# A graph network kernel: ELU computed on transposed features, a projection through two PSUM banks, and query spreading and key requests reordered

**Trace summary.** How to read it: one execution, slowest core, us unless ns; L and a number is a source line. 1 busy time by engine, 2 the same in 40 slices (tenths; PEclk the granted TensorE clock), 3 DMA queues, 4 the chain that set the end, 5 groups by cost and what they waited for, 6 DMA issues and landing times.

```text
span 1747.2 us, 27255 instructions
## 1 busy us (share of the span) xinstructions
PE 1544.5 (88%) x6490; PEld 901.4 (52%) x6494; DVE 998.5 (57%) x2491; ACT 183.2 (10%) x360; POOL 1054.2 (60%) x1190
## 2 busy tenths in 40 slices
PE   3787969999987997999879988876899999899997
PEld 1343635555547554666545544443555556455553
DVE  8899653454540888888867776551443543222332
ACT  0210111111110111011100011112011111000000
POOL 2682546665535778887167655432677775377674
PEclk9897989999995999889989999886699999899999
DMA  6322049887740113111178866552113113489897
GB/s 229 120 98 82 37 167 338 285 264 241 233 133 3 46 48 101 30 38 38 37 254 277 268 224 208 181 158 70 20 47 110 47 38 56 163 305 299 286 301 268
DMA packets 86645, 268.61 MB, mean 154 GB/s; under 512 B 31867, under 2 KB 32242, under 8 KB 86582
## 3 DMA queue, kind: packets, MB, share of 16 engines
q0 software_dynamic: 51840, 199.49, 37.1%
q1 hardware_dynamic: 34742, 68.32, 10.9%
HBM read 236.18 MB, written 31.57 MB: 153 GB/s over the span
## 4 chain that ended last, share of the span: by engine, by line
PE 61%; POOL 15%; issue 8%; DMA 7%; DVE 7%; ACT 1%; DVEq 1%; SPq 0%; POOLq 0%; PEldq 0%; ACTq 0%
PE ps L1121 14%; PE ps L1161 11%; PE ps L1092 11%; POOL ring L438 10%; PE ps L1163 6%; PE ps L1164 5%; PE ps L1007 3%; PE ps L1034 3%; DMA ring<-rows,idxr 2%; PE ps L1037 2%; DVE stage L666 2%; PE ps L1050 2%; POOL ring L411 2%; DMA ring<-rows,idx 1%; DMA ring<-rows,idxs 1%
## 5 line engine op out<-in xcount | busy, mean ns | idle before, releaser
L1121 PE MATMUL ps<-wreg,hT 128*128 128x384 f32 x1440 | 486.4, 500 | 7.5 <-PEq L1114 6.6
L438 POOL DMA_INDIRECT ring<-keys,idxr x360 | 383.9, 1066 | 167.0 <-issue 110.2
L411 POOL DMA_INDIRECT ring<-rows,idxr x304 | 300.1, 987 | 218.9 <-PE ps L1161 82.6
L1121 PEld LDWEIGHTS ps<-wreg,hT 128*128 128x128 f32 x1440 | 280.5, 196 | 202.2 <-issue 22.8
L1161 PE MATMUL ps<-ring,zw 128*128 x664 | 240.4, 523 | 26.6 <-DVE zw L911 26.5
L1092 PE MATMUL ps<-ring,zw 128*128 x664 | 235.1, 499 | 18.8 <-DVE zw L744 18.7
L841 DVE TENSOR_TENSOR hn<-hn,al 128x1024 f32 (+1 forms) x166 | 137.5, 828 | 119.5 <-POOL al L449 79.3
L411 POOL DMA_INDIRECT ring<-rows,idx x152 | 146.1, 961 | 96.2 <-PE ps L1092 82.1
L1161 PEld LDWEIGHTS ps<-ring,zw 128*128 128x128 f32 x664 | 133.3, 204 | 131.7 <-issue 69.0
L909 DVE TENSOR_TENSOR ring<-ring,al x166 | 159.3, 960 | 42.8 <-SPq L328 24.8
L1092 PEld LDWEIGHTS ps<-ring,zw 128*128 128x128 f32 x664 | 114.3, 191 | 93.7 <-issue 49.6
(11 more groups left out here) (175 smaller groups left out, 1340.5 us busy)
## 6 DMA issues: line engine op xcount, KB each, us to landing
wreg<-in_L_gnn_W SPq DMA_DIRECT2D x12, 2304.0 KB, 10.6
rows<-stage SPq DMA_DIRECT2D x30, 386.0 KB, 2.6
rows<-stage SPq DMA_DIRECT2D x30, 384.5 KB, 3.0
ring<-keys,idxr POOLq DMA_INDIRECT x360, 2.6
ring<-rows,idxr POOLq DMA_INDIRECT x304, 4.6
rows<-wreg SPq DMA_DIRECT2D x10, 384.0 KB, 3.1
xs<-in_x SPq DMA_DIRECT2D x3, 1152.0 KB, 10.3
out_x<-xs SPq DMA_DIRECT2D x9, 384.0 KB
```

Of the source, the lines that this page charges most:

```text
L411: nc.gpsimd.indirect_dma_start(ring[:, t % (2 * RING), 0:WIDTH[l]], None, rows[l], bass.IndirectOffsetOnAxis(idx[:, t:t + 1], 0)).then_inc ...
L438: nc.gpsimd.indirect_dma_start(kb[:, n % KSEMS, t % KB, 0:4], None, keys[l], bass.IndirectOffsetOnAxis(idxr[:, t:t + 1], 0)).then_inc(k_in ...
L1121: last = mm(ps[:, 2 * (nt % 2) + h, 0:HALF], hT[:, k, nt * P:(nt + 1) * P], wreg[:, r % 2, k, h * HALF:(h + 1) * HALF], start=(k == 0), st ...
```

**Timings so far.**

| | before |
|---|---|
| time, median of 3 runs (lowest to highest) | 1744.78 us (1741.37 to 1746.79) |
| profiled execution: own time / span | 1749.11 / 1747.2 us |
| mean granted clock of TensorE | 0.912 |
| busy share: PE / DVE / ACT / POOL | 88 / 57 / 10 / 60 % |
| layer 1, spread of queries closed / projection starts | 565.1 / 568.7 us |
| layer 1, first / last aggregation matmul | 885.0 / 1173.5 us |
| layer 2, keys by node copied by VectorE | 1199.66 us |
| layer 2, spread of queries | 1201.4 to 1241.8 us |
| layer 2, projection starts / last maxima spread ends | 1244.9 / 1503.0 us |
| layer 2, gathers of keys start | 1209.2 us |

**Computes.**

```python
def rgat_conv(x, W, q, k, b, src, dst, etype, heads, ...):
    xr = einsum('nd,rdf->rnf', x, W)                 # three projections
    oi, oj = xr[etype, dst], xr[etype, src]
    alpha = leaky_relu(oi @ q + oj @ k, 0.2)         # query + key, per edge and head
    e = exp(alpha - segment_max(alpha, dst)[dst])
    a = e / (segment_sum(e, dst)[dst] + 1e-16)
    return segment_sum(a * oj, dst) + b

h = relu(layernorm(x1))
h = elu(rgat_conv(h, W1, q1, k1, b1, ..., heads=4))
out = x1 + rgat_conv(h, W2, q2, k2, b2, ..., heads=1)
```

**Change tried.**

- ELU of layer 1. TensorE transposes the divided rows before bias and ELU. ScalarE reads the transposed tile from PSUM, where a feature is a partition, so the bias is a column: six activations give relu(-(x+b)), six give relu(x+b) straight into hT, one takes the exponential. VectorE adds the two parts minus one, in place. The bias addition of VectorE, and its wait for the division, are gone. A tile is transposed one boundary earlier than before.
- Projection. It goes through banks 0 and 1 only, so it no longer waits for VectorE to read the spread queries.
- Order in layer 2. The spread of the queries comes after the first (node tile 0), second (1, 2) and third (3 to 9) projection tile.
- Keys. GpSimd asks for three batches ahead of the score instead of two, and each gather first waits for the fourth before it. The bias of layer 2 is loaded ahead of layer 1.

```diff
 KBATCHES = 2 * NPAIR // KB
-KSEMS = 3
+KSEMS = 4
+KAHEAD = 3
...
+KFLIGHT = 4
...
+CREDIT = 2
+SPREAD_AFTER = {1: {}, 2: {0: (0,), 1: (1, 2), 2: (3, 4, 5, 6, 7, 8, 9)}}
...
-                        nc.gpsimd.indirect_dma_start(kb[:, n % KSEMS, t % KB, 0:4], None, keys[l], bass.IndirectOffsetOnAxis(idxr[:, t:t + 1], 0)).then_inc(k_in[l][n % KSEMS], 16)
+                        if t >= KFLIGHT:
+                            pool.wait_ge(k_in[l][t % KFLIGHT], 16 * (t // KFLIGHT))
+                        nc.gpsimd.indirect_dma_start(kb[:, n % KSEMS, t % KB, 0:4], None, keys[l], bass.IndirectOffsetOnAxis(idxr[:, t:t + 1], 0)).then_inc(k_in[l][t % KFLIGHT], 16)
...
                     batch = al[:, n * KB * H:(n + 1) * KB * H]
-                    pool.wait_ge(k_in[l][n % KSEMS], 16 * KB * (n // KSEMS + 1))
+                    for s in range(KFLIGHT):
+                        pool.wait_ge(k_in[l][s], 16 * KB // KFLIGHT * (n + 1))
+                    pool.sem_inc(turn, 1)
...
-                ask_keys(0)
-                ask_keys(1)
+                for n in range(KAHEAD):
+                    ask_keys(n)
                 pool.wait_ge(qs_ready, l)
                 for n in range(KBATCHES):
                     score(n)
-                    if n + 2 < KBATCHES:
-                        ask_keys(n + 2)
+                    if n + KAHEAD < KBATCHES:
+                        ask_keys(n + KAHEAD)
...
-                        copy_t(NW + 2 * NT + nt, hT[:, :, nt * P:(nt + 1) * P]).then_inc(t_free, 1)
+                        n = NW + 2 * NT + nt
+                        act.wait_ge(t_ready, n + 1)
+                        if nt >= 1:
+                            act.wait_ge(h2_ready, nt)
+                        for k in range(KT):
+                            last = nc.scalar.activation(etmp[:, k * P:(k + 1) * P], tbuf(n)[:, k * P:(k + 1) * P], ACT.Relu, bias=b1c[:, 1, k:k + 1], scale=-1.0)
+                        last.then_inc(elu_neg, 1)
+                        for k in range(KT):
+                            last = nc.scalar.activation(hT[:, k, nt * P:(nt + 1) * P], tbuf(n)[:, k * P:(k + 1) * P], ACT.Relu, bias=b1c[:, 0, k:k + 1])
+                        last.then_inc(t_free, 1)
+                        act.wait_ge(elu_neg, nt + 1)
+                        nc.scalar.activation(etmp[:, :], etmp[:, :], ACT.Exp, scale=-1.0).then_inc(elu_exp, 1)
 
                     for j in range(NT):
...
-
-                        act.wait_ge(elu_in, j + 1)
                         if j >= 1:
-                            act.wait_ge(hn_ready, 2 * NT + j)
-                        nc.scalar.activation(etmp[:, :], hn[:, j % 2, :], ACT.Relu, scale=-1.0).then_inc(elu_neg, 1)
-                        act.wait_ge(elu_neg, j + 1)
-                        nc.scalar.activation(etmp[:, :], etmp[:, :], ACT.Exp, scale=-1.0).then_inc(elu_exp, 1)
-                        if j >= 2:
-                            node_tile(j - 2)
-                    for j in (NT - 2, NT - 1):
-                        node_tile(j)
+                            node_tile(j - 1)
+                    node_tile(NT - 1)
...
                     dve.wait_ge(w_used[l], 2 * bnd[j + 1] + 2 * RING)
+                    if l == 1 and j >= 1:
+                        dve.wait_ge(divided, j)
...
-                def add_bias(j):
-
-                    if j == 0:
-                        dve.wait_ge(s_bias[1], 16)
-                    dve.wait_ge(divided, j + 1)
-                    V.tensor_tensor(hn[:, j % 2, :], hn[:, j % 2, :], bias[:, :], ALU.add).then_inc(elu_in, 1)
-                    dve.wait_ge(elu_in, j + 1)
-
                 def elu(j):
 
                     dve.wait_ge(elu_exp, j + 1)
-                    V.scalar_tensor_tensor(hn[:, j % 2, :], etmp[:, :], -1.0, hn[:, j % 2, :], ALU.add, ALU.max).then_inc(hn_ready, 1)
+                    dve.wait_ge(t_free, NW + 2 * NT + j + 1)
+                    h2 = hT[:, :, j * P:(j + 1) * P]
+                    V.scalar_tensor_tensor(h2, etmp[:, :].rearrange("p (k c) -> p k c", k=KT), -1.0, h2, ALU.add, ALU.add).then_inc(h2_ready, 1)
...
-                            if j >= 2:
-                                elu(j - 2)
-                            add_bias(j - 1)
+                            if j >= 3:
+                                elu(j - 3)
                         else:
                             residual(j - 1)
                 if l == 1:
+                    elu(NT - 2)
                     elu(NT - 1)
...
-                pe.wait_ge(hn_ready, l * NT + nt + 1)
-                pe.wait_ge(t_free, n if l == 1 else n - 1)
+                if l == 2 and nt % 2 == 1 and nt >= 3:
+                    by_node(l, nt // 2 - 1)
+                if l == 1:
+                    pe.wait_ge(hn_ready, NT + nt + 1)
+                    pe.wait_ge(t_free, n)
+                else:
+                    pe.wait_ge(divided, nt + 1)
+                    pe.wait_ge(t_free, n - 1)
                 for k in range(KT):
                     last = nc.tensor.transpose(tbuf(n)[:, k * P:(k + 1) * P], hn[:, nt % 2, k * P:(k + 1) * P], ident[:, :])
                 last.then_inc(t_ready, 1)
-                if l == 2 and nt % 2 == 0 and nt >= 2:
-                    by_node(l, nt // 2 - 1)
...
-                pe.wait_ge(q16_ready, l)
-                pe.wait_ge(st_tail, 2 * (SPREAD - 1))
-                spread_open(BANK_Q, SQ)
-                for j in range(NT):
-                    spread(j, q16, BANK_Q, R * H, SQ)
-                spread_close(BANK_Q, SQ, q_spread[l])
-                pe.wait_ge(spread_read, 2 * l - 1)
-
-
-                pe.sem_inc(stage_in[l], 4)
+                pe.sem_inc(stage_in[l], CREDIT)
+
+                def spread_queries(tiles):
+                    if tiles[0] == 0:
+                        pe.wait_ge(q16_ready, l)
+                        pe.wait_ge(st_tail, 2 * (SPREAD - 1))
+                        spread_open(BANK_Q, SQ)
+                    for j in tiles:
+                        spread(j, q16, BANK_Q, R * H, SQ)
+                    if tiles[-1] == NT - 1:
+                        spread_close(BANK_Q, SQ, q_spread[l])
+
+                if not SPREAD_AFTER[l]:
+                    spread_queries(range(NT))
 
                 def project(r, nt):
                     for h in range(2):
 
                         pe.wait_ge(stage_in[l], r * (2 * NT) + (2 * nt + h + 1))
                         for k in range(KT):
-                            last = mm(ps[:, 2 * (nt % 2) + h, 0:HALF], hT[:, k, nt * P:(nt + 1) * P], wreg[:, r % 2, k, h * HALF:(h + 1) * HALF], start=(k == 0), stop=(k == KT - 1))
+                            last = mm(ps[:, h, 0:HALF], hT[:, k, nt * P:(nt + 1) * P], wreg[:, r % 2, k, h * HALF:(h + 1) * HALF], start=(k == 0), stop=(k == KT - 1))
                         last.then_inc(p_ready, 1)
...
                 for r in range(R):
                     pe.wait_ge(s_w[l], r + 1)
                     if r == 1:
+                        pe.wait_ge(spread_read, 2 * l - 1)
                         spread_open(BANK_M, SM)
                     for nt in range(NT):
                         project(r, nt)
+                        if r == 0 and nt in SPREAD_AFTER[l]:
+                            spread_queries(SPREAD_AFTER[l][nt])
...
+                    if l == 1 and j >= 2:
+
+                        for nt in ([j - 2] if j < NT else [j - 2, j - 1]):
                             to_features(2, nt)
```

More of the change, by code:

```diff
@@ L42 @@
 KBATCHES = 2 * NPAIR // KB
-KSEMS = 3
+KSEMS = 4
+KAHEAD = 3
+KFLIGHT = 4
+assert KB % KFLIGHT == 0
 assert KBATCHES * KB == 2 * NPAIR
 SPREAD = 6
+CREDIT = 2
+SPREAD_AFTER = {1: {}, 2: {0: (0,), 1: (1, 2), 2: (3, 4, 5, 6, 7, 8, 9)}}
 BANK_Q, BANK_M = 2, 6
@@ L178, in gnn_kernel @@
         stats = sb("stats", [P, 2, 6])
+        b1c = sb("b1c", [P, 2, KT])
         mv = sb("mv", [P, NT, 2])
@@ L247, in gnn_kernel @@
         qs_ready = sem("qs_ready")
-        k_in = {l: [sem(f"k_in{l}_{i}") for i in range(KSEMS)] for l in (1, 2)}
+        k_in = {l: [sem(f"k_in{l}_{i}") for i in range(KFLIGHT)] for l in (1, 2)}
         k_sum = {l: sem(f"k_sum{l}") for l in (1, 2)}
@@ L260, in gnn_kernel @@
         rz_ready, divided = sem("rz_ready"), sem("divided")
-        elu_in, elu_neg, elu_exp = sem("elu_in"), sem("elu_neg"), sem("elu_exp")
+        elu_neg, elu_exp, h2_ready = sem("elu_neg"), sem("elu_exp"), sem("h2_ready")
+        s_b1, b1_neg = sem("s_b1"), sem("b1_neg")
         rows_go = {l: sem(f"rows_go{l}") for l in (1, 2)}
@@ L293, in _ @@
                     sp.dma_start(qk1[:, :, a, :], v.rearrange("(t p) h -> p t h", p=P)).then_inc(s_qk, 16)
+            with nc.allow_non_contiguous_dma(reason="a small vector"):
+                sp.dma_start(b1c[:, 0, :], bd[1].rearrange("(k p) -> p k", p=P)).then_inc(s_b1, 16)
             def prepare_load(l, r, buf):
@@ L338, in _ @@
             sp.wait_ge(x1_ready, NT)
-            sp.dma_start(bias[:, :], bd[1].partition_broadcast(P)).then_inc(s_bias[1], 16)
```

(23 more changed lines are left out.)

**Effect.** The edit saved 1.5% of the run time.

| | before | after |
|---|---|---|
| time, median (lowest to highest) | 1745.78 us (1741.37 to 1747.0) | 1717.53 us (1714.45 to 1720.24) |
| ratio of after to before | | 0.9845, 95% interval 0.9827 to 0.9863 |
| span of the profiled execution | 1747.2 us | 1716.4 us |
| mean granted clock of TensorE | 0.912 | 0.924 |

What follows compares the result with a forecast made beforehand. It took TensorE with its boundary gaps to bound layer 1's aggregation, GpSimd to pace layer 1's scores, and late maxima to hold TensorE in layer 2: 1745 - 24 + 4 + 10 = 1735 us, range 1715 to 1752 us.

Steps and rivals of the forecast that it cites:

- What bounds the aggregation: Layer 1's aggregation: TensorE bounds it, with gaps at node tile boundaries; shortening these saves 23 us over eight boundaries.
- The step that failed: Layer 1's aggregation: rows gathered by DMA have less slack, so 5 us of the 23 us are taken back.
- The tail: From 1173.5 us to the keys at 1199.7: fewer bias and ELU hand-overs, twelve small activations more per tile, 6 us less.
- Layer 1's score stage: VectorE follows GpSimd; a third batch of keys makes the first score 4 us later, the pace stays: 4 us more.
- Layer 2: Three projection tiles delay the first score; TensorE waits some 16 us for maxima of node tiles 0 and 1: 10 us more.

**Why the time fell by 28 us where 10 us were forecast.**

**The main cause.** The gain comes from the boundaries of node tiles in layer 1's aggregation, through two effects of 29 and 15 us. TensorE's gaps there, in which VectorE waited for a division on ScalarE and then added a bias, shrank from 44.9 to 16.0 us. The stretches between the gaps, with the same 664 matmuls, fell from 243.5 to 228.7 us, because TensorE's granted clock mostly no longer dropped behind a gap (0.98 over the aggregation instead of 0.92). The change that does this, bias and ELU computed on transposed features and each tile transposed one boundary earlier, took the kernel from 1745.3 to 1704.9 us when it ran alone. The remainder of the change gave 12 us of that back.

**What bounds the aggregation: right, but the term was mis-sized.** The prediction named the gaps as what the change takes away, and valued them at 23 us, by 1.8 and 4.2 us for what would be left of each. What was left is 1.0 to 1.25 us and 3.7 us (0.4 us at the one boundary without transposes): 29 us less.

**The step that failed: the sums were taken to last as long as before, and 5 us were to be given back because gathered rows would have less slack.** The first did not hold, and the second only in part. The stretches with the sums got 15 us shorter, where 5 us more were forecast. The trace of the kernel before had it: the tile of 48 matmuls took 18.60 us behind a gap, 2.9 us more than the 15.7 us of such a tile at a granted clock of 1.00, and the granted clock there was 0.85. With the kernel before left as it was and only its gaps filled by unused matmuls, and the gaps nearly as long as before (44.1 us in all), the kernel took 17.6 us less, and the clock behind the gaps was 1.00. So a gap of 5 us cost about 8 us: itself, and 2.9 us for some 5 us at 1.2 instead of 2.4 GHz. The page "TensorE: Matmul & The Clock Gate" of the Trainium skill, in its section "HAM oscillation — how this bites in real kernels", describes this pattern for a kernel that waits for data before each tile, so that each tile starts at the low level. The traces here agree: 0.79 to 0.87 in the sums of the last six tiles before, 1.00 in five of the same six after (0.91 in the other). As to the rows, DMA was busy 0.82 of the aggregation instead of 0.70. TensorE's waits inside the tiles grew by 1.7 us. The longest, 2.4 us, stood behind a wait of 3.0 us of VectorE for a gathered row, in the tile whose clock was 0.91, and the eight matmuls behind it took 4.55 instead of 2.86 us.

**The tail: wrong.** The forecast let it lose 6 us, by one layer of hand-overs that falls away, and it takes 27.1 instead of 26.2 us. Three tiles still need their ELU after the last sum, as a tile is transposed only when the sums of the two tiles behind it are done; and each passes about 5 us of work in a chain through ScalarE (twelve activations of 128x128, 3.3 us, and an exponential) and VectorE. TensorE idles 5.0 and 9.0 us in between, and its query matmuls, 2.75 us at full clock, take 4.2 and 5.2 us.

**Layer 1's score stage: right.** Forecast 4 us more, by a third batch of key gathers ahead of the first score; measured 2.7 us more (363.5 to 366.2 us), and 363.4 us in the kernel with the ELU part alone, which has two batches. The five traces scatter by about 1 us here, as the kernel with its gaps filled took 362.2 us with nothing changed in this stage.

**Layer 2: right in mechanism, 2 us short in size, and that partly by luck.** The forecast was that three projection tiles in front of the closed spread delay the first score and that TensorE then waits some 16 us for the maxima of the first two node tiles, 10 us more in sum. It waits 10.0 and 7.1 us, and the stage is 12.3 us longer. With the spread put back in front the kernel took 1704.8 instead of 1717.5 us. The forecast's own terms, 16 us of waits less 4 to 5 us saved around the spread, are 11 to 12 us, not 10. Its first score was to come 23 us later and came 18 us later, 10 of them with the spread in front too, so the third batch of keys has a part in the delay. Two terms were missing and nearly cancel: the interleaved projection tiles and those behind a wait run at a lower clock (9.8 us more), and the spread itself is 9.7 us shorter in three parts.

**What stays open.** The keys of layer 1 came 2.8 us earlier in the profiled execution after, in a part whose work the change leaves as it was. In the five traces they lie at 518.7 to 521.5 us, with the two lowest (518.7 and 519.3 us) in the two kernels that have the two-bank projection and the third batch. With one trace of each kernel this may be scatter; the cause is not shown. Nor is it shown how much of the shorter gaps is the bias that VectorE no longer adds, and how much the earlier transpose.

**What to carry to other kernels.**

Price a gap on TensorE by its length and by the clock behind it: compare the same group of matmuls behind a gap and far from one, and read the granted clock of both stretches before saying what taking the gap away is worth. Moving a hand-over at the end of a tile off the engine that feeds TensorE can pay even when the total work grows: here ScalarE is busy for 198.5 us instead of 183.2 us. Work moved in front of a producer delays all that hangs on it; saving TensorE's own wait of 3 us was not worth a fifth score that came 14 us later than with the spread in front; the kernel took 13 us more for it.

**What the runs showed of the hardware.**

- Unused matmuls in gaps of the same length made a kernel 17.6 us faster (ratio 0.99): the granted clock of the sums behind them went from 0.79 to 0.87 to 1.00.
- Gaps of about 1 us, and boundaries of 3.7 us that TensorE fills with matmuls of its own, left the clock at 1.00. Behind the two gaps of 2.8 and 2.9 us in the kernel before, it was 0.93 once and 1.00 once.
- A clock is lost behind the spread too: the projection tiles of 24 matmuls right behind it took 10.7 and 11.0 us at a granted clock of 0.74 and 0.72, against 7.98 us at 1.00.
- The spread matmuls of layer 2 (bf16, 9 columns) run in groups of 12 of about 1.9 us each, at 2.35 us a group. Right behind a projection tile the first 24 took 1.13 to 1.27 us. Three such quick starts, some 3 us each, are most of the difference between 30.7 us in three parts and 40 us in one. What holds the later groups was not tried:

```profile
1201.32 1.18 PE L1048 MATMUL ps<-q,stT 128*128 128x9 bf16 x24
1202.90 1.90 PE L1048 MATMUL ps<-q,stT 128*128 128x9 bf16 x12 [0.40 <-issue]
```
